# Row-sum reciprocals placed ahead of the first low part, and the normalised row turned behind the second chunk group

### Which function is being tuned?

```python
x = x + jnp.tanh(g_xattn[l]) * xattn(_layernorm(x), ctx, Wq, Wk, Wv, Wo, bo)
x = x + jnp.tanh(g_ffn[l]) * ffn(_layernorm(x), ...)
...
scores = jnp.einsum('bhsd,bhkd->bhsk', q, k) * scale     # 16 heads, 77 keys
probs = jax.nn.softmax(scores, axis=-1)
out = jnp.einsum('bhsk,bhkd->bhsd', probs, v)
out = out.transpose(0, 2, 1, 3).reshape(B, S, H * Dh) @ Wo + bo
```

### What was edited?

Two things move, and nothing is added or taken away. On VectorE, the reciprocals of the 16 row sums of tile s-1 move from in front of the layer-norm statistics to directly in front of the first low part of the probabilities. On TensorE, the transposes of the next tile's normalised row (`XB` from `xn1`) move from between the first and the second chunk group of the probabilities to behind the second. The waits move along with the instructions.

```diff
                     turn_probs(0)
+                    turn_probs(1)
                     t = s.at(1)
                     if t.exists(NT):
                         pe.wait_ge(xn1_d, t.done(T0))
                         for c in range(KC):
                             m = turn(XB[:, c * P:(c + 1) * P], xn1[:, t.slot(2), c * P:(c + 1) * P], ident[:])
                         m.then_inc(t1, 1)
-                    turn_probs(1)
                     scores(1)
...
-                    if r.exists(NT):
-                        dve.wait_ge(ex_d, r.done(T0 * 3, 3))
-                        wait(dve, nrm_d, r.at(-2).done(T0 * 3, 3))
-                        v.reciprocal(rinv[:, r.slot(2), :], esum[:, r.slot(2), :]).then_inc(rc_d, 1)
                     if in_y:
                         dve.wait_ge(yc_d, t.done(T0))
                         v.bn_stats(bst[:, 1, t.slot(2), :], x1[:, t.slot(2), :]).then_inc(st2, 1)
...
                         v.tensor_tensor(ohr[:, qb], oh[:, qb], MB[:, E:2 * E].unsqueeze(1).broadcast_to(both),
                                         ALU.mult).then_inc(rb_d, 1)
+                    if r.exists(NT):
+                        dve.wait_ge(ex_d, r.done(T0 * 3, 3))
+                        wait(dve, nrm_d, r.at(-2).done(T0 * 3, 3))
+                        v.reciprocal(rinv[:, r.slot(2), :], esum[:, r.slot(2), :]).then_inc(rc_d, 1)
                     probs_low(0)
```

### Where does the old version spend its time?

How to read it: one execution, slowest core, us unless ns; L and a number is a source line. 1 busy time by engine, 2 the same in 40 slices (tenths; PEclk the granted TensorE clock), 3 DMA queues, 4 the chain that set the end, 5 groups by cost and what they waited for, 6 DMA issues and landing times.

```text
span 1344.9 us, 35180 instructions
## 1 busy us (share of the span) xinstructions
PE 1236.4 (92%) x8236; PEld 1124.8 (84%) x8237; DVE 1041.2 (77%) x3925; ACT 850.4 (63%) x3115; POOL 644.4 (48%) x970
## 2 busy tenths in 40 slices
PE   8989999999858999999999899999998479999997
PEld 6979999999756899999898788888887469999996
DVE  4668999999996666666665799999999856666664
ACT  3558888888753666666654777777788434444442
POOL 2313666666662444444461245555557724444444
PEclk9899999999879999999999999999999789999998
DMA  7001222225443444444440121222254324444443
GB/s 197 19 12 45 81 79 68 76 80 175 146 161 94 73 75 78 73 76 74 68 96 1 32 64 61 81 65 76 76 163 142 123 57 79 80 73 79 78 72 52
DMA packets 98214, 110.95 MB, mean 82 GB/s; under 512 B 11825, under 2 KB 88881, under 8 KB 98097
## 3 DMA queue, kind: packets, MB, share of 16 engines
q1 hardware_dynamic: 71504, 73.68, 18.5%
q0 software_dynamic: 26592, 35.93, 15.6%
HBM read 62.05 MB, written 47.51 MB: 81 GB/s over the span
## 4 chain that ended last, share of the span: by engine, by line
PE 50%; DVE 29%; ACT 8%; issue 8%; DMA 2%; SPq 1%; POOLq 1%; POOL 1%; DVEq 0%; PEldq 0%; PEld 0%; ACTq 0%
PE SC L533 8%; PE SC L534 8%; PE SC L535 8%; ACT EX L867 7%; DVE PTl L1047 6%; PE PT L762 5%; DVE nmx L1057 3%; DVE EX L1105 3%; PE MB L535 2%; PE MB L533 2%; PE MB L534 2%; PE SC L636 2%; DVE bst L1114 2%; PE XB L755 1%; DVE xTl L1180 1%
## 5 line engine op out<-in xcount | busy, mean ns | idle before, releaser
L867 ACT ACTIVATE EX<-SC,nmx 128x77 f32<-128x77 f32 x1024 | 318.9, 345 | 51.7 <-DVE nmx L1057 51.5
L867 ACT ACTIVATION_READ_ACCUMULATOR EX<-SC,nmx 128x1 f32 x1024 | 232.6, 227 | 0.0
L533 PE MATMUL YB<-VW,PTh 128*128 128x264 f32 x640 | 191.6, 299 | 1.6 <-DVE PTl L1047 1.6
L534 PE MATMUL YB<-VW,PTh 128*128 128x264 f32 x640 | 185.1, 289 | 0.0
L535 PE MATMUL YB<-VW,PTl 128*128 128x264 f32 x640 | 184.6, 288 | 0.0
L1553 POOL DMA_INDIRECT out<-yt,spot x71 | 110.1, 1550 | 151.3 <-DMA out<-yt,spot 83.5
L1553 POOL DMA_INDIRECT x_between<-yt,spot x71 | 109.7, 1544 | 151.7 <-DMA x_between<-yt,spot 107.7
L1508 POOL DMA_INDIRECT expert_rows_in<-xn,slot x128 | 136.6, 1067 | 63.5 <-issue 44.6
L533 PE MATMUL SC<-A,xTh 128*128 128x462 f32 (+1 forms) x384 | 143.3, 373 | 2.4 <-DVE xTl L1180 2.1
L855 ACT ACTIVATE PTh<-PT 128x512 fp32r<-128x512 f32 (+1 forms) x192 | 104.1, 548 | 64.0 <-PE PT L654 63.7
L535 PE MATMUL SC<-A,xTl 128*128 128x462 f32 (+1 forms) x384 | 137.5, 358 | 0.0
(11 more groups left out here) (307 smaller groups left out, 3621.8 us busy)
## 6 DMA issues: line engine op xcount, KB each, us to landing
xgt<-expert_rows_in SPq DMA_DIRECT2D x142, 132.0 KB
Wraw<-in_up SPq DMA_DIRECT2D x16, 512.0 KB, 4.8
Wraw<-in_dn SPq DMA_DIRECT2D x16, 512.0 KB, 6.1
xin<-in_x SPq DMA_DIRECT2D x32, 128.0 KB
xr<-in_x SPq DMA_DIRECT2D x32, 128.0 KB, 2.2
x_between<-x SPq DMA_DIRECT2D x32, 128.0 KB, 2.5
xin<-x_between SPq DMA_DIRECT2D x32, 128.0 KB
xr<-x_between SPq DMA_DIRECT2D x32, 128.0 KB, 2.4
```

The costliest lines, as they stand in the source:

```text
L533: mm(ps, hi_w, hi_m, start=first, stop=False)
L534: mm(ps, hi_w, lo_m, start=False, stop=False)
L867: m = f(EX[:, q, h * NKEY:(h + 1) * NKEY], SC[g][:, k:k + NKEY], ACT.Exp, bias=nmx[:, q, h:h + 1], accum_out=esum[:, q, h:h + 1])
```

### How fast was the old version?

| what | before |
|---|---|
| time, median of 3 | 1343.86 us (1341.78 to 1345.7) |
| profiled execution, its own time | 1346.63 us |
| its span in the trace | 1344.9 us |
| mean granted TensorE clock | 0.964 |
| PE busy | 1236.4 us (92%) |
| VectorE busy | 1041.2 us (77%) |
| ScalarE busy | 850.4 us (63%) |
| GpSimd busy | 644.4 us (48%) |

### What was predicted before the run?

The prediction had VectorE set layer 0's pace and, in layer 1, stay nearly full but wait 0.44 us a step for an exponential. It summed 1344 - 9 - 5 = 1330 us, less 1 for TensorE: 1329 us, range 1320 to 1340.

### Faster or slower?

Change in run time: -1.3%.

With the change the kernel took 1324.82 us, the median of 4 runs (1321.11 to 1330.34), beside 1342.82 us for the kernel before (1341.37 to 1345.7): 18.0 us less, a ratio of 0.9867 with a 95% interval from 0.9828 to 0.9906. That is 13 to 23 us. The profiled execution after took 1330.34 us, the slowest of its four; that of before took 1346.63 us.

The account below looks back on a forecast made before the run.

Parts of the forecast that it names:

- the wait goes and nothing takes its place: Layer 1, VectorE: the reciprocal's wait for the last exponential, 0.44 us a step, is lost, and TensorE can follow.
- The feared stalls: Both layers: statistics and first low part stall 0.15 us in 64 steps, another exponential wait appears: 1353 us; slower, chance 0.06.
- the first term: Layer 1 attention loop: VectorE loses a 0.44 us wait before the reciprocal in about 21 steps, 9 us saved.
- layer 0 stays where it is: Layer 0 attention loop: VectorE is full and no wait on its path goes, so time is unchanged within 2 us.
- the second term: Layer 1: VectorE's one-hot comparison gets past GpSimd's residual addition, up to 0.5 us in 21 steps, 10 us; by half, 5.
- TensorE's freed wait: TensorE, at the edges: its lost wait for the normalised row was put at 1 us off the total.

### Why was the prediction right, and where it was not?

**The main cause.** In layer 1, VectorE had stood idle before the reciprocal of the row sums until ScalarE had made the last exponential of the step before. The exponentials waited in turn for key maxima that VectorE makes, so this was a closed loop, and it set the step. In the kernel before, the chain of work that sets the time runs through it (start us, length us, what):

```profile
901.33 0.56 DVE nmx L1057
901.91 0.08 ACT EX L867
...
902.44 1.08 ACT EX L867 x7
...
904.04 1.23 ACT EX L867 x8
905.30 0.04 DVE rinv L1111
```

Another run bears this out. With GpSimd's addition to the residual cut from 256 to 8 columns in the kernel before, VectorE reached the maxima about half a microsecond sooner, the step fell from 9.43 to 8.94 us, and the wait before the reciprocal stayed as it was (0.45 us as a mean, 0.44 without the cut). Behind the first maxima and the ranks, the reciprocal finds its sums ready. The idle time before the reciprocals fell from 16.8 us to none, and the kernel from 1342.82 to 1324.82 us. With the reciprocals moved alone it took 1323.13 us, a ratio of 0.9855 (0.9829 to 0.9882); with only the transposes on TensorE moved it took 1342.17 us, a ratio of 0.9995 (0.9984 to 1.0006).

**Right: the wait goes and nothing takes its place.** 0.44 us a step was predicted from the waits of layer 1; the step fell from 9.43 to 8.95 us, by 0.48 us. The feared stalls came to little. The statistics of the new residual row, now only one small operation behind the one that makes the row, took 0.41 us as a mean in layer 1 instead of 0.37. The first low part of the probabilities, delayed by the reciprocal, waited 0.5 us once in 160 us of layer 1.

**Mis-sized: the first term, 21 x 0.44 = 9 us.** The size of a step's wait was right and the number of steps was not. The view of the reciprocals in the kernel before has 26 such waits in layer 1, of 14.0 us together: 1.85 and 1.52 us in the first two steps, at 751 and 758 us, and then 24 of about 0.44 us. The last two of these fall in steps in which the weights are already being prepared. From the first to the last reciprocal layer 1 became 11.8 us shorter.

**Wrong: layer 0 stays where it is.** It became 4.2 us shorter by the same measure, from 277.2 to 273.0 us (274.2 with the reciprocals moved alone, 276.2 with the transposes moved alone). Its first two steps had 1.85 and 0.96 us of the same wait, which a window from the middle of the loop, full at 39.82 of 40 us, can't show; only the second of them lies between the first and the last reciprocal. Most of the rest comes from the middle of the loop. VectorE waited for nothing there, and yet a step fell from 8.71 us (low parts of the next row at 288.71, 297.42 and 306.13 us) to some 8.6 us (300.86, 309.44 and 318.03 us). It goes with VectorE's first normalisation and a small operation of GpSimd. Before:

```profile
287.27 0.77 DVE L1105 TENSOR_TENSOR EX<-EX,rinv 128x539 f32<-128x539 f32 x1
...
287.90 0.26 POOL L1471 TENSOR_SCALAR vre<-mv 128x1 f32<-128x1 f32 x1
```

After:

```profile
290.91 0.70 DVE L1105 TENSOR_TENSOR EX<-EX,rinv 128x539 f32<-128x539 f32 x1
...
291.58 0.26 POOL L1471 TENSOR_SCALAR vre<-mv 128x1 f32<-128x1 f32 x1
```

Before the change the normalisation took 0.77 us in nearly every step in the middle of layer 0; in one step in which it took 0.71 us (at 278.63 us), the step was 8.62 us long. So a second hold-up between the two engines is the likely cause of most of this, but no run took it away by itself, and it stays not shown.

**Wrong: the second term, 5 us as a half chance of 10.** It held that the one-hot comparison (0.67 us where a like operation takes 0.15) was held up by GpSimd's addition to the residual, and that VectorE, coming earlier, would get past it. The first half is shown: with that addition cut from 256 to 8 columns in the kernel before, the comparison fell from 0.64 to 0.17 us, and the kernel took 1330.03 us, a ratio of 0.9903 (0.9882 to 0.9924). The second half failed. VectorE did get past with the comparison: it had started 0.10 us after the addition and now started 0.94 us before it, since GpSimd's list had also come later against VectorE's. But VectorE then met the addition in its normalisation, which held the addition up, and in the sum of the one-hot rows, which the addition held up: that sum rose from 0.15 to 0.73 us. The hold-up moved from the comparison to the sum, four instructions further on, and kept its price, by the mean durations of the two in layer 1 (635 to 193 ns for the comparison, 153 to 695 ns for the sum: 0.44 us gained and 0.54 us lost). With the addition cut short after the change, the step fell on to 8.47 us and the time to 1309.56 us.

**Why the total fitted all the same.** 1329 us was the sum 1344 - 9 - 5, less 1. The 5 us never came. In their place stood the first term, which was too small (the same wait came to 14.0 us, and layer 1 became 11.8 us shorter), and 4.2 us from layer 0, which was put at nothing. The measured 1324.82 us lies in the range of 1320 to 1340 and within 5 us of the forecast, and that closeness is in part luck: the mechanism of the first term was right, and errors of the other terms offset each other.

**TensorE's part.** The prediction gave TensorE's freed wait 1 us and otherwise only the role of letting it follow. It wasn't needed for that: with its old order TensorE waited 0.38 us a step for the normalised row, and the time was the same.

### What carries over to other kernels?

An engine that executes its list in order pays for a wait at the place where the instruction stands, not where its result is needed; an instruction whose input comes late and whose reader comes later still can stand nearer to its reader. Count such a wait over the whole loop by the view of the one instruction, not by a window from the middle times a guessed number of steps: here the whole view said 14.0 us for layer 1 (16.8 us for both layers), and the window times the guess 9. And when two engines hold each other up, getting one instruction out of the way is not enough: look at what the other engine's operation meets next. Here the comparison got clear of the addition by 0.77 us, from its end to the addition's start, and a later instruction paid instead.

### What did the runs show of the hardware?

GpSimd's addition and VectorE's operations held each other up when both of VectorE's inputs lay in SBUF. The same addition of 256 columns took 738 ns in layer 1 before and 1318 ns after, as a mean; in single steps 0.74 and 1.35 us. The 0.61 us more is most of VectorE's normalisation, 0.71 us, which started 20 ns after GpSimd's record did and wasn't lengthened. The record of the held-up addition began before it got to run, so here the length, and not the start, tells who had to wait. The clearest number is that of the addition of 8 columns: 205 ns in layer 1 where it met no such operation (the kernel before with the short addition), 748 ns as a mean beside that normalisation (the kernel after with it). VectorE's maxima over PSUM beside the same addition, in layer 0, lengthened neither (0.63 us, with the addition at 0.73 us).

The Trainium skill, in "SBUF — State Buffer", section "Who interferes with whom", says that a VectorE instruction with two SBUF inputs contends with a GpSimd instruction that reads SBUF, and that the contention is "an exclusive lock". The traces agree: the one-hot sum of 8 columns went from 153 to 695 ns as a mean, and in the step shown it ends at 890.73 us, beside 890.70 us for GpSimd's addition, so what it took was set by the addition and not by its own size.

A TensorE that the records show busy all the time was not at its limit. In the kernel after it was busy 40.00 of 40 us in layer 0, with 290 matmul records in the window and a step of some 8.6 us. With GpSimd's addition cut short it was again busy 40.00 of 40 us in layer 1, but with 296 records and a step of 8.47 us. Its instructions for a step are the same in both layers. The granted clock was 1.00 in both windows, the level of 2.4 GHz.
